# Moving the waits of the DMA-issuing engine behind their producers in a fused attention and mixture-of-experts kernel

## What was changed

In the routing, the normalised rows that the products read and that `spread_rows` copies are now made in place in `res`, so ScalarE waits for the store of `res` (`x1_out`) before it overwrites it. The transposed rows (`xf`) lie in `rows` and no longer in `copies`. The load of a unit is cut in two, `rows_load` (waits for the step "top" of the unit before) and `res_load` (waits for the last spread of the unit before). In attention SyncE's order is new: stores, spreads and loads of the routing come after the steps they wait for. In the expert loop a unit begins every 34 slots and not every 36, the second spread stands at slot 45 of a unit and not at 40, the loads for the next unit at 30 and 49 and not both at 41, the loads of finished parts three slots later in their tile and six slots later in the loop. An expert's weights come in one transfer, zero padding included, where there were three; the first three experts are loaded in the last quad of attention, into the space of attention's input buffers. Four of the page buffers and the four output buffers now lie in attention's accumulator. SyncE no longer waits at the end of attention for the accumulator's store. The first steps of the 13th unit run at the end of attention. The rank products are three products on fp32r with a running sum (`sofar`, two small VectorE steps) where there were eight on fp32.

```diff
--- before.py
+++ after.py
...
@@ class Route, __init__
+        self.upper_in = self.copies[:, 1, 0:P]
+        self.lower_in = self.copies[:, 0, 0:P]
+        self.xf = self.rows[:].rearrange("p t d -> p (t d)").rearrange("p (c n) -> p c n", c=self.C)
...
@@ class Route
-    def unit_load(self, sp, u, src=None):
+        sp.dma_start(self.upper_in, c["upper"]).then_inc(self.const_in, DMA)
+        sp.dma_start(self.lower_in, c["lower"]).then_inc(self.const_in, DMA)
+
+    def rows_load(self, sp, u, src=None):
+
+        if u:
+            sp.wait_ge(self.step, self.after(u - 1, "top"))
+        sp.dma_start(self.rows[:], self.acc_d[u // self.units][:, self.tiles_of(u)] if src is None else src).then_inc(self.rows_in, DMA)
+
+    def res_load(self, sp, u):
 
         if u:
             sp.wait_ge(self.spread, u * TG * DMA)
-        sp.dma_start(self.rows[:], self.acc_d[u // self.units][:, self.tiles_of(u)] if src is None else src).then_inc(self.rows_in, DMA)
-        if u:
-            sp.wait_ge(self.x1_out, u * DMA)
-            sp.wait_ge(self.step, self.after(u - 1, "stats2b"))
-        sp.dma_start(self.res[:], self.x_d[u // self.units][:, self.tiles_of(u)]).then_inc(self.rows_in, DMA)
+        sp.dma_start(self.res[:], self.x_d[u // self.units][:, self.tiles_of(u)]).then_inc(self.res_in, DMA)
...
-        src = self.rows[:, t].unsqueeze(1).to_broadcast([P, TOPK, self.D])
+        src = self.res[:, t].unsqueeze(1).to_broadcast([P, TOPK, self.D])
...
     def act_apply(self, act, u, k):
 
         act.wait_ge(self.step, self.after(u, f"shift{k}"))
-        src = self.rows if k == 1 else self.res
+        if k == 2:
+            act.wait_ge(self.x1_out, (u + 1) * DMA)
+        a = self.rows if k == 1 else self.res
         for t in range(TG):
-            act.activation(self.rows[:, t], src[:, t], ACT.Identity, bias=self.nb[:, t:t + 1], scale=self.rstd[:, t:t + 1]).then_inc(self.applied, 1)
+            act.activation(a[:, t], a[:, t], ACT.Identity, bias=self.nb[:, t:t + 1], scale=self.rstd[:, t:t + 1]).then_inc(self.applied, 1)
...
-            act.wait_ge(self.sent, (u * 12 + 1) * DMA)
...
-                    last = pe.transpose(ps[:, (c * TG + t) * P:(c * TG + t + 1) * P], self.rows[:, t, c * P:(c + 1) * P], ident[:])
+                    last = pe.transpose(ps[:, (c * TG + t) * P:(c * TG + t + 1) * P], self.res[:, t, c * P:(c + 1) * P], ident[:])
...
-            pe.wait_ge(self.step, self.after(u, "chosen"))
-            for t in range(TG):
-                p = ps[:, t * E:(t + 1) * E]
-                pe.matmul(p, self.upper[:], self.chosen[:, t], start=True, stop=False)
-                if t:
-                    pe.matmul(p, self.ones[:], self.chosen[:, 0], start=False, stop=False)
-                pe.matmul(p, ident[:], self.count[:], start=False, stop=True)
-            p = ps[:, TG * E:(TG + 1) * E]
-            pe.matmul(p, self.ones[:], self.chosen[:, 0], start=True, stop=False)
-            pe.matmul(p, self.ones[:], self.chosen[:, 1], start=False, stop=False)
-            last = pe.matmul(p, ident[:], self.count[:], start=False, stop=True)
+            pe.wait_ge(self.step, self.after(u, "sofar1"))
+            n = TG * E
+            sofar = self.sofar[:].rearrange("p t e -> p (t e)")
+            pe.matmul(ps[:, 0:n + E], self.lower[:], sofar, start=True, stop=False)
+            pe.matmul(ps[:, 0:n], self.upper[:], sofar[:, E:n + E], start=False, stop=False)
+            last = pe.matmul(ps[:, n:n + E], self.upper[:], sofar[:, n:n + E], start=False, stop=True)
...
-            last = dve.tensor_reduce(chosen[:], hit[:].rearrange("p t k e -> p t e k"), AX.X, ALU.add)
+            last = dve.tensor_reduce(chosen[:, 1:], hit[:].rearrange("p t k e -> p t e k"), AX.X, ALU.add)
+        elif name == "sofar0":
+            dve.wait_ge(self.step, self.after(u, "chosen"))
+            last = dve.tensor_tensor(sofar[:, 0:TG], sofar[:, TG].bitcast(F32).unsqueeze(1).to_broadcast([P, TG, E]), chosen[:, 0:TG], ALU.add)
+        elif name == "sofar1":
+            dve.wait_ge(self.step, self.after(u, "sofar0"))
+            last = dve.tensor_tensor(sofar[:, TG], sofar[:, TG - 1].bitcast(F32), chosen[:, TG], ALU.add)
...
@@ def attention, SyncE
+            def restart(b):
+
+                sp.wait_ge(route.acc_out, DMA * b)
+                sp.wait_ge(route.rows_in, ((b - 1) * quads + 1) * DMA)
+                sp.dma_start(acc[:], bo_d.unsqueeze(1).to_broadcast([P, tiles, D])).then_inc(acc_in, DMA)
+
+            def rows_ahead(b, before):
+
+                sp.wait_ge(tr, b * (heads * UH + ULN) + ULN + (0 if before is None else before * quads * len(TURNS)))
+                sp.dma_start(x[:], x_d[b + 1]).then_inc(x_in, DMA)
...
+            def body(n, i, after, b, late):
...
+                out_load(0)
+                value_load(0)
+                key_load(0, 0)
+                key_load(0, 1)
+                value_load(1)
+                if b is not None:
+                    route.unit_store(sp, u)
+                key_load(1, 0)
+                out_load(1)
+                if late is not None:
+                    late()
+                blanks_out(0)
+                if b is not None:
+                    route.spread_rows(sp, u, 0)
+                key_load(1, 1)
+                blanks_out(1)
+                if b is not None:
+                    route.spread_rows(sp, u, 1)
+                    if i < quads - 1:
+                        route.rows_load(sp, u + 1)
+                if i == quads - 1 or b is not None:
+                    route.res_load(sp, u + 1)
+            def batch(b, before, last):
+                def late():
+                    if b:
+                        restart(b)
+                    if last is LAST:
+                        rows_ahead(b, before)
+                for i in range(quads):
+                    body(b * quads + i, i, PLAIN if i < quads - 1 else last, before, None if i else late)
 
                 own = uses(last)[0]
                 done = len(FIRST) + (b + 1) * (quads * NUSE) - NUSE
+                if last is END:
+                    sp.wait_ge(w_ok, batches * quads * 4)
+                    sp.wait_ge(wv_ok, batches * quads * 2)
+                    for e in range(3):
+                        sp.dma_start(shared[:, e * both_d.shape[2]:(e + 1) * both_d.shape[2]], both_d[e]).then_inc(weights_in[e], DMA)
                 sp.wait_ge(work_lo, done + own[(3, OUT, 0)] + 1)
+                route.rows_load(sp, b * quads, acc[:, tiles - TG:tiles])
                 sp.wait_ge(work_lo, done + len(own))
...
@@ def attention, ends of ScalarE and VectorE
+            route.act_root(act, route.near, 1)
+            for name in route.MID:
+                route.vector(dve, name, route.near)
...
@@ def experts
-        xs = sb("xs", [P, 8, D])
+        xs_low = sb("xs", [P, 4, D])
+        xs = [xs_low[:, n] for n in range(4)] + [acc[:, n] for n in range(4, 8)]
...
-        y = sb("y", [P, 4, D])
+        y = acc[:, 0:4]
...
-        UNIT = [-2 + 36 * n for n in range(units)]
+        UNIT = [-2 + 34 * n for n in range(units)]
         TURN_AT = (21, 23, 27)
-        SPREAD_AT = (33, 40)
-        WORDS_AT = (34, 41)
+        SPREAD_AT = (31, 45)
+        WORDS_AT = (32, 42)
...
-        FAR_AT |= {(24, 1): "top", (24, 3): "idx", (25, 1): "hit0", (25, 3): "hit1", (26, 1): "chosen", (26, 3): "rsum", (27, 1): "weight"}
-        FAR_AT |= {(28 + n // 3, GAPS[n % 3]): name for n, name in enumerate(NAMES[NAMES.index("later"):])}
-        PAIR = [68 + 12 * g for g in range(12)]
+        FAR_AT |= {(24, 1): "top", (24, 3): "idx", (25, 1): "hit0", (25, 3): "hit1", (25, 4): "chosen", (26, 1): "sofar0", (26, 3): "sofar1",
+                   (26, 4): "rsum", (27, 1): "weight"}
+        FAR_AT |= {(28 + n // 5, n % 5): name for n, name in enumerate(NAMES[NAMES.index("later"):])}
+        PAIR = [74 + 12 * g for g in range(12)]
         BASE = (batches - 1) * units
-        END_AT = pages + 1
+        END_AT = PAIR[-1] + 24
...
-            if 35 <= o < 41:
-                return (o - 35,)
+            if 34 <= o < 40:
+                return (o - 34,)
             if u == BASE + units - 1:
-                return (6 + o - 42,) if 42 <= o < 48 else ()
-            return (6 + (o - 42) // 2,) if 42 <= o < 54 and o % 2 == 0 else ()
+                return (6 + o - 43,) if 43 <= o < 49 else ()
+            return (6 + (o - 43) // 2,) if 43 <= o < 55 and o % 2 else ()
...
@@ def experts, SyncE
-                sp.dma_start(raw_gu[e % 3], wgu_d[e]).then_inc(w_in[e % 3], DMA)
-                sp.dma_start(raw_dn[e % 3][:, 0], wdn_d[e, 0:P]).then_inc(w_in[e % 3], DMA)
-                if e == 0:
-                    sp.wait_ge(zeroed, 1)
-                sp.dma_start(raw_dn[e % 3][0:F - P, 1], wdn_d[e, P:F]).then_inc(w_in[e % 3], DMA)
+                sp.dma_start(raw[e % 3], both_d[e]).then_inc(w_in[e % 3], DMA)
...
+                if n == 4:
```

(139 more changed lines are left out.)

26 lines of the change are left out of this document (8 added, 18 removed).

## The computation

```python
# x: (4, 1024, 256); 16 heads of 128; 16 experts, hidden width 176, top 6 per token
def _layernorm(x, axis=-1, eps=1e-05):
    m = jnp.mean(x, axis=axis, keepdims=True)
    v = jnp.var(x, axis=axis, keepdims=True)
    return (x - m) / jnp.sqrt(v + eps)

def attention(query):
    q, k, v = (query @ w_z + b_z for z in "qkv")            # each split into heads
    logits = einsum('bthd,bThd->bhtT', q, k) * rsqrt(128.0) # causal mask
    attn = einsum('bhtT,bThd->bthd', softmax(logits), v)
    return attn.reshape(4, 1024, 2048) @ w_o + b_o

def moe(h):                                                 # h: (4096, 256)
    scores = softmax(h @ gate_w.T)
    topk_w, topk_idx = top_k(scores, 6)                     # weights are not renormalised
    for e in range(16):
        out = (silu(h @ w_gate[e].T) * (h @ w_up[e].T)) @ w_down[e].T
        y = y + cw[:, e:e + 1] * out                        # cw holds topk_w at topk_idx, else 0
    return y

x = x + _layernorm(attention(_layernorm(x)))
x = x + _layernorm(moe(_layernorm(x)))
```

## The kernel as it stood

| | before |
|---|---|
| time, median of 3 runs (lowest to highest) | 2681.54 us (2679.02 to 2684.69) |
| time of the profiled execution | 2681.78 us |
| its span | 2679.6 us |
| busy in the span: PE / DVE / ACT / POOL | 92% / 67% / 56% / 42% |
| PE busy in 1960 to 1980 us (attention) | 20.00 of 20 us, granted clock 1.00 |
| PE busy in 2000 to 2020, 2020 to 2040, 2040 to 2060 us (change of stage) | 12.41, 8.38, 17.50 of 20 us, clock 0.94, 0.50, 0.88 |
| PE busy in 2140 to 2160 and 2240 to 2260 us (expert stage) | 13.50 and 11.09 of 20 us, clock 0.91 and 0.83 |
| PE busy in 2540 to 2560 us (expert stage, after the last unit) | 19.47 of 20 us, clock 1.00, 145 matmuls |
| PE busy in 2640 to 2660 and 2660 to 2680 us (tail) | 1.69 and 0.00 of 20 us |

### Its profile

How to read it: one execution, slowest core, us unless ns; L and a number is a source line. 1 busy time by engine, 2 the same in 40 slices (tenths; PEclk the granted TensorE clock), 3 DMA queues, 4 the chain that set the end, 5 groups by cost and what they waited for, 6 DMA issues and landing times. The chain is left out here.

```text
span 2679.6 us, 50402 instructions
## 1 busy us (share of the span) xinstructions
PE 2460.7 (92%) x17152; PEld 2289.0 (85%) x17152; DVE 1805.2 (67%) x5056; ACT 1489.2 (56%) x3691; POOL 1135.4 (42%) x1417
## 2 busy tenths in 40 slices
PE   7999999999999999999999999999986987978894
PEld 6999998888889888989898888889885987878894
DVE  6766677677767776777778777677667545655565
ACT  4555555556555555555555555555554654655563
POOL 3333333234445343535353534444345444445343
PEclk9999999999999999999999999999997998999997
DMA  6232220111111112111111211111117446666565
GB/s 215 72 104 100 72 72 17 68 35 58 52 62 60 38 37 99 60 33 60 33 60 36 87 35 58 39 54 60 48 35 216 127 135 192 175 190 188 158 176 156
DMA packets 165253, 239.36 MB, mean 89 GB/s; under 512 B 48768, under 2 KB 125968, under 8 KB 164496
## 3 DMA queue, kind: packets, MB, share of 16 engines
q1 hardware_dynamic: 140656, 177.09, 21.4%
q0 software_dynamic: 24352, 59.05, 6.9%
HBM read 143.49 MB, written 96.07 MB: 89 GB/s over the span
## 5 line engine op out<-in xcount | busy, mean ns | idle before, releaser
L723 POOL TENSOR_SCALAR prob<-prob,rtotal 128x1024 f32<-128x1024 f32 (+7 forms) x512 | 385.5, 753 | 1090.1 <-DVE rtotal L921 1088.1
L970 DVE TENSOR_TENSOR pTl<-ps_t,pTh 128x512 fp32r<-128x512 f32 (+3 forms) x768 | 410.1, 552 | 153.0 <-ACT pTh L848 150.4
L794 ACT ACTIVATE prob<-ps_s,least 128x1024 f32<-128x1024 f32 (+7 forms) x512 | 377.7, 738 | 143.1 <-DVE least L916 141.9
L848 ACT ACTIVATE pTh<-ps_t 128x512 fp32r<-128x512 f32 (+3 forms) x768 | 348.2, 489 | 88.2 <-PE ps_t L1109 87.9
L916 DVE CUSTOM_DVE_ANT_0 ps_s<-ps_s,mask 128x1024 f32<-128x1024 f32 (+7 forms) x512 | 386.9, 756 | 8.6 <-PE ps_s L1060 8.2
L1109 PE MATMUL ps_t<-ident,prob 128*128 128x128 f32 x2304 | 346.5, 277 | 41.7 <-POOL prob L723 16.8
L1072 PE MATMUL ps_w<-pTh,vh 128*128 128x256 f32 (+1 forms) x1280 | 355.8, 278 | 13.8 <-DVE pTl L970 10.6
L1072 PE MATMUL ps_w<-pTh,vl 128*128 128x256 f32 (+1 forms) x1280 | 361.0, 282 | 0.0
L1072 PE MATMUL ps_w<-pTl,vh 128*128 128x256 f32 (+1 forms) x1280 | 359.8, 281 | 0.0
L1392 POOL DMA_INDIRECT parts<-y,tags x224 | 220.9, 986 | 265.3 <-ACT y L1450 246.5
L1109 PEld LDWEIGHTS ps_t<-ident,prob 128*128 128x128 f32 x2304 | 263.5, 142 | 78.5 <-POOL prob L723 36.1
(11 more groups left out here) (216 smaller groups left out, 6117.3 us busy)
## 6 DMA issues: line engine op xcount, KB each, us to landing
sorted<-in_blank SPq DMA_DIRECT2D x8, 3626.0 KB, 13.8
xs<-sorted SPq DMA_DIRECT2D x224, 128.0 KB
copies<-rows SPq DMA_DIRECT2D x32, 768.0 KB, 4.6
shared<-parts SPq DMA_DIRECT2D x24, 768.0 KB, 5.3
w_raw<-in_wqk SPq DMA_DIRECT2D x64, 256.0 KB, 4.6
wv_raw<-in_wv SPq DMA_DIRECT2D x32, 256.0 KB, 4.7
wo_raw<-in_wo SPq DMA_DIRECT2D x32, 256.0 KB, 5.0
late<-parts SPq DMA_DIRECT2D x8, 768.0 KB, 9.0
```

Of the source, the lines that this page charges most:

```text
L723: pool.tensor_scalar(e, e, rtotal[:, r % 4:r % 4 + 1], 1.0, ALU.mult, ALU.mult).then_inc(prob_ok, 1)
L794: act.activation(probs(r, nb * n).rearrange("p (b n) -> p b n", b=nb), ps_s[:, r % 2, 0:nb, 0:n], ACT.Exp, bias=least[:, r % 4:r % 4 + 1], ...
L848: act.activation(turned(0, s, 4 * n, nb)[:, :, half * P:(half + 1) * P], src, ACT.Copy).then_inc(tr_hi, 1)
L970: dve.tensor_tensor(lo, src, hi.bitcast(F32), ALU.subtract).then_inc(tr_lo, 1)
```

## A guess before measuring

Attention was taken as bound by TensorE, the expert stage as TensorE starved by SyncE's fixed order. Terms of 34 and 8, 20 and 14 us sum to 76 us, giving 2606 us, range 2580 to 2642.

## Timing with the edit

New time over old: 0.9621, so faster.

| | before | after |
|---|---|---|
| time, median (lowest to highest) | 2681.69 us (2679.02 to 2684.69) | 2580.59 us (2577.71 to 2581.42) |
| ratio to before, 95% interval | | 0.9621 (0.9604 to 0.9637) |
| span of the profiled execution | 2679.6 us | 2578.9 us |
| PE busy share of the span, mean granted clock | 92%, 0.973 | 94%, 0.986 |

A forecast was written before the change was run, and what follows sets the result against it.

The forecast's parts named there:

- main reason: Expert stage: TensorE starves at the change of stage and around routing units, because SyncE's fixed order blocks while page loads wait.
- First term: Expert stage after the change of stage: later slots remove 34 of 40 us of page waits, plus 8 us of clock.
- Second term: Change of stage: earlier pages, three experts already there and shorter turns of the weight chain bring 20 us.
- each turn of the weight chain gets shorter: Change of stage: turns holding loads of 4.80 and 4.52 us and issues ahead shorten, part of the 20 us.
- Third term: Rank products: three on fp32r instead of eight fp32 save about 1 us per unit, 14 us in 16 units after hiding.
- The way to the other side: ScalarE's wait for the residual rows' store costs 69 us on the path, stalls only move: 2717 us, slower at 0.05.
- The tail: End of the kernel: some 37 us that the change leaves as they are.

## Review

### Why the prediction was right, and what it sized wrong

The forecast was 2606 us, 2580 to 2642; the kernel took 2580.59 us. Its direction and its main reason hold. That the time lies inside the range is luck: it is 0.6 us above the lower end, and one of the four executions (2577.71 us) is below it. The sum of 76 us was 25 us short; of its three terms one was too large and two too small, and the errors in part cancel.

**The main cause of the gain.** SyncE issues page loads, spreads, unit loads and loads of finished parts in one order, and in the expert loop it met several of them before what they wait for was done. In the trace before it stood 71.8 us at the second spread (the copying of rows in the routing of two token tiles, a unit) in four units and 38.8 us at three loads of parts; behind each of these waits the page loads stood too. TensorE ran dry, nine times and 40.1 us in all, and its clock fell when it resumed, to 0.66 of full speed in the 5 us behind one such stall. With the changed slots the expert loop behind the weights took 500.6 us and not 568.9. With the slots of the routing (spreads, words, sends and loads for the next unit) and its pitch put back alone the kernel took 2620.8 us, with the loads of parts put back alone 2602.3 us; if the two add up, which no run with both shows, they make 40.2 + 21.7 = 61.9 of the 68.3 us. With nothing but the second spread moved from slot 45 back to 40 it took 2604.1 us, 23.5 us more than after. The Trainium skill, on the page "DMA: Bandwidth & Descriptors", section "Anatomy of one DMA — SWDGE (gpsimd) path", says that a semaphore wait happens on the issuing sequencer, ahead of the dispatch. This case agrees: SyncE issued no page load from 2127.5 to 2146.3 us while it waited 18.1 us at a spread.

**First term, the expert loop: 42 us forecast, 68.3 measured.** The step said that 34 of 40 us of waits for pages and 8 us of clock would go. The waits for pages in the loop went altogether, 40.1 us to none. The clock was the mis-sized part: busy time at the missing share of the clock, summed over windows, fell from 26.8 to 6.1 us, so 20.7 us came back and not 8. The forecast took it from the look of a few windows, 0.83 to 0.91, and did not sum them. Two smaller parts were not in this term: the wait for the second half of the page owners (4.9 to 1.1 us), which hung on the last unit's sends, and the rank products of the loop's own four units (4.3 us of loop when they were put back), which the forecast had in its third term. As a check, TensorE's idle time in this stretch fell from 69.6 to 26.4 us and its busy time from 499.3 to 474.2 us, together 68.3 us.

**Second term, the change of stage: 20 us forecast, 10.1 measured.** The step that failed is that each turn of the weight chain gets shorter. Pages did come earlier: from attention's last product to the first page's transpose it is 5.4 us and not 10.0. But the 16 splits of weights still took 43.4 us from first to last start, against 48.6. The gain is at the first three experts, whose weights were already there; from the fourth split to the last it is 34.4 us against 34.9, so a turn of the chain did not get shorter. The single transfer of 608 KB did not land sooner than the last of its three forerunners: in the chain of waits it took up to 6.23 us, where the three-part load showed 4.80 and 4.52 us. From the chain after (start us, length us):

```profile
2000.13 3.96 DMA shared<-in_both
...
2012.13 5.45 DMA shared<-in_both
...
2020.72 6.23 DMA shared<-in_both
```

With the first three experts loaded in the expert stage the kernel took 2586.0 us, so the early load gives some 5 us.

**Third term, the rank products: 14 us forecast, 25.9 measured when they alone were put back.** The place was right, TensorE's path in attention, where nothing hides them. The forecast took 1 us a unit and then some off for hiding; the eight products held TensorE 1.75 us a unit and the three hold it 0.33 us, 1.42 us less. That is 17.0 us in the 12 units of attention, and 4.3 us came back in the loop, together 21.3 us. The rest of the 25.9 us is about what the clock cost more: with the fp32 products put back it took 10.3 us in attention, against 1.5 to 3.4 us in the four profiles with fp32r products that were compared. Of it 6.8 us lie right behind the products of four units, and the trace before shows no lower clock behind any of its 12. So some 21 us of the 101.1 us are the products' own, and 25.9 us overstates them.

**What it left out.** Attention ended 23.3 us earlier, and the rank products' own 17.0 us leave 6.3 us. The trace before has two waits of TensorE for probabilities that GpSimd normalises, behind a change of batch entry, 4.2 us before 530 us and 3.2 us in 1000 to 1050 us, with the clock at 0.86 and 0.72 in a window of 10 us at each; in the trace after they are gone. GpSimd, which splits the weights and normalises the probabilities in one order, waited there for a load of weights, 5.5 us at the first of the two places and 4.4 us at the second, and 17.1 us in attention as a whole; in the trace after it waits for none. So SyncE's new order in attention, which puts the weight loads ahead of the reloads at the change of entry, is the likely cause of that rest; it was not put back alone, so what it gives in time is not shown. With the fp32 products put back alone these two waits stayed away, and attention ended 1.1 us before that of the kernel before although the clock took 6.8 us behind the products there. So an estimate for the new order is 6 to 8 us. Waits of GpSimd before, 40 to 1960 us:

```profile
POOL w_raw L707 <- DMA w_raw<-in_wqk: 17.1, 6, 5.5
```

**The way to the other side did not come.** ScalarE's new wait for the store of the residual rows was to cost up to 4.3 us a unit. In the trace after, no idle time of ScalarE is put down to that store. The tail stayed as forecast, 38.0 us before and 39.0 after.

**The sum.** Put back one at a time, the routing slots with their pitch cost 40.2 us, the loads of parts 21.7, the fp32 products 25.9 and the late weights 5.4, together 93.2 of the 101.1 us. No run had several of them back, so that they add up is not shown, and the 25.9 us hold some 5 us that the kernel before did not lose. The rest lies with the changes that were not put back alone.

### What to carry to other kernels

Where one engine issues all transfers in a fixed order, read its own waits first: a wait of 18 us there on something off the critical path is a wait of every load behind it, and moving one instruction by five slots was worth 23 us here. When a stall goes, count what the clock gives back as well; here it was 20.7 us beside 40.1 us of stalls, and it is read by summing busy time and clock over all windows. A few narrow products on an engine that is busy all the time cost their full length, however small they look: here 1.42 us in each of 12 units. A change put back alone can also cost more than it brought, as the clock did here.

### What the runs showed of the hardware

A stretch in which TensorE counts as busy can still be followed by a lower clock. With the eight fp32 products of 16 columns put back, the clock was 0.74 of full speed from 810 to 815 us, right behind products that ran from 806.73 to 808.5 us, with TensorE busy 4.86 and 5.00 of 5 us in the two windows. This was seen behind the products of four of the 12 units in attention. In the kernel before, which has the same eight products, the clock was 1.00 behind all 12, so the products are not the whole condition; what else it takes stays open.

The one transfer of an expert's weights moved 608 KB and landed in 5.1 us at the median, and the three that it replaces (352, 128 and 48 KB) in 3.3, 3.5 and 4.0 us, each from its own issue. The three issues of one expert started within some 0.9 us, so by an estimate from these numbers its last part landed some 4.9 us after the first issue, no later than the one transfer. What fewer transfers save is issue time on SyncE: 0.33 us for most experts where three issues took about 1.2 us (0.33 and twice 0.43).
